# Cross-attention and quantised feed-forward: a ring of eight split tiles, shared memory for centred x, and a cast moved to ScalarE

### What is the reference?

```python
def xattn(x, context, Wq, Wk, Wv, Wo, bo):
    q, k, v = heads(x @ Wq), heads(context @ Wk), heads(context @ Wv)
    attn = softmax(einsum('bihd,bjhd->bhij', q, k) * DH ** -0.5)
    return merge(einsum('bhij,bjhd->bihd', attn, v)) @ Wo + bo

def act_quant(x):
    scale = 127 / clip(max(abs(x), -1), 1e-5)
    return clip(round(x * scale), -128, 127) / scale

def weight_quant(w):
    scale = 1 / clip(mean(abs(w)), 1e-5)
    return clip(round(w * scale), -1, 1) / scale

def bitlinear(x, w):
    return act_quant(x) @ weight_quant(w).T

def ffn(x, w_gate, w_up, w_down):
    g, u = bitlinear(x, w_gate), bitlinear(x, w_up)
    return bitlinear(square(relu(g)) * u, w_down)

x = x + xattn(layernorm(x), ctx, Wq, Wk, Wv, Wo, bo)
x = x + ffn(layernorm(x), w_gate, w_up, w_down)
```

### Which lines change?

The ring of split transposed x has eight places instead of two. Tiles 0 to 6 are split before the first normalising, 7 and 8 in step 0, and the others as the table `SPLIT_IN` says. The centred x is written into the memory of the transposed x. TensorE's loop over tiles 6 to 11 is unrolled. The high part of batch 1's BW is cast by ScalarE, the first group behind ScalarE's step 0, the other two behind its step 1; VectorE still forms the low parts.

```diff
@@ -56,6 +56,7 @@
 WC = 1024
 TAIL = CTX - P // 2
 WARM_UP = 7
+RING = 8
 
 
 def build(nc, x, x_t, ctx_t, wq_t, wk, wv, wo, bo, wg_t, wu_t, wd_t, out):
@@ -68,7 +69,6 @@
 
 
         x_sb = sb("x_sb", [P, TILES, D])
-        xc_sb = sb("xc_sb", [P, TILES, D])
         ctx_sb = sb("ctx_sb", [PC, KC, B * CTX])
         wq_sb = sb("wq_sb", [P, HC, D])
         wk_sb = sb("wk_sb", [PC, KC, INNER])
@@ -91,10 +91,11 @@
         bw_lo = sb("bw_lo", [P, B, PT, D], F32R)
 
         xt_sb = sb("xt_sb", [P, TILES, KD, P])
+        xc_sb = xt_sb[:, :, :, :].rearrange("p t k q -> p t (k q)")
         wq_sum = sb("wq_sum", [P, HC])
         wq_mean = sb("wq_mean", [P, HC])
-        xt_hi = sb("xt_hi", [P, 2, KD, P], F32R)
-        xt_lo = sb("xt_lo", [P, 2, KD, P], F32R)
+        xt_hi = sb("xt_hi", [P, RING, KD, P], F32R)
+        xt_lo = sb("xt_lo", [P, RING, KD, P], F32R)
         expd = sb("expd", [P, 2, ROWS])
         probs = sb("probs", [P, 2, PAD])
         pt_hi = sb("pt_hi", [P, PT, P], F32R)
@@ -300,16 +301,16 @@
                                    inv_sum[:, u, :].rearrange("p (c e) -> p c e", e=2).unsqueeze(3)
                                    .to_broadcast([P, HC, 2, TAIL]), ALU.mult).then_inc(probs_done, 1)
 
-            def split_x(t, u):
-
-                one = bass.ds(t, 1)
-                if after(t, 2):
-                    pool.wait_ge(scores_done, t - 1)
-                pool.tensor_copy(xt_hi[:, u, :, :], xt_sb[:, one, :, :].rearrange("p a k q -> p (a k) q")
-                                 ).then_inc(xt_hi_done, 1)
+            def split_x(t):
+
+                if t >= RING:
+                    pool.wait_ge(scores_done, t - RING + 1)
+                if t % XG == 0:
+                    pool.wait_ge(xt_in[t // XG], 16)
+                pool.tensor_copy(xt_hi[:, t % RING, :, :], xt_sb[:, t, :, :]).then_inc(xt_hi_done, 1)
                 pool.wait_ge(xt_hi_done, t + 1)
-                pool.tensor_tensor(xt_lo[:, u, :, :], xt_sb[:, one, :, :].rearrange("p a k q -> p (a k) q"),
-                                   xt_hi[:, u, :, :].bitcast(F32), ALU.subtract).then_inc(xt_lo_done, 1)
+                pool.tensor_tensor(xt_lo[:, t % RING, :, :], xt_sb[:, t, :, :], xt_hi[:, t % RING, :, :].bitcast(F32),
+                                   ALU.subtract).then_inc(xt_lo_done, 1)
 
             def centre(t):
 
@@ -343,24 +344,21 @@
             def step(t, u):
 
                 normalise(t, u)
-                if inside(t + 3):
-                    split_x(t + 3, 1 - u)
+                for ahead in SPLIT_IN[t]:
+                    split_x(ahead)
                 if after(t, 2):
                     centre(t - 2)
 
-            pool.wait_ge(xt_in[0], 16)
-            split_x(0, 0)
-            split_x(1, 1)
+            SPLIT_IN = ((7, 8), (), (9, 10), (11, 12), (13,), (), (14,), (), (), (), (), (15,), (), (), (), ())
+            for t in range(4):
+                split_x(t)
             invert_std(0)
-            split_x(2, 0)
+            for t in range(4, 7):
+                split_x(t)
             step(0, 0)
-            pool.wait_ge(xt_in[1], 16)
             step(1, 1)
             invert_std(1)
             for t in range(2, TILES + 2):
-                if t == 4:
-                    for g in range(2, NG):
-                        pool.wait_ge(xt_in[g], 16)
                 if t < TILES:
                     step(t, t % 2)
                 else:
@@ -392,6 +390,12 @@
                     act.activation(pt_hi[:, PT_CUT[n], :], pt_ps[n].rearrange("p (k q) -> p k q", q=P),
                                    ACT.Copy).then_inc(pt_hi_done, 1)
 
+            def round_bw(n):
+                b, kt, count, ps = BW_GROUPS[n]
+                act.wait_ge(bw_done, n + 1)
+                act.activation(bw_hi[:, b, kt:kt + count, :].rearrange("p k d -> p (k d)"), ps[:, 0:count * D],
+                               ACT.Copy).then_inc(bw_hi_done, 1)
+
             def exps(t, u):
 
                 act.wait_ge(bias_done, t + 1)
@@ -440,7 +444,10 @@
             exps(0, 0)
             exps(1, 1)
             step(0, 0)
+            round_bw(BG)
             step(1, 1)
+            round_bw(BG + 1)
+            round_bw(BG + 2)
             sum_w(2)
             step(2, 0)
             step(3, 1)
@@ -572,8 +579,9 @@
             def split_bw(n):
                 b, kt, count, ps = BW_GROUPS[n]
                 hi, lo = (m[:, b, kt:kt + count, :].rearrange("p k d -> p (k d)") for m in (bw_hi, bw_lo))
-                dve.wait_ge(bw_done, n + 1)
-                dve.tensor_copy(hi, ps[:, 0:count * D]).then_inc(bw_hi_done, 1)
+                if n < BG:
+                    dve.wait_ge(bw_done, n + 1)
+                    dve.tensor_copy(hi, ps[:, 0:count * D]).then_inc(bw_hi_done, 1)
                 dve.wait_ge(bw_hi_done, n + 1)
                 dve.tensor_tensor(lo, ps[:, 0:count * D], hi.bitcast(F32), ALU.subtract).then_inc(bw_lo_done, 1)
 
@@ -855,7 +863,7 @@
                     for k in range(KD):
                         for right in rights:
                             for s in range(2):
-                                last = pe.matmul(bank[2 * u + s][:, 0:HALF], left[:, u, k, :],
+                                last = pe.matmul(bank[2 * u + s][:, 0:HALF], left[:, t % RING, k, :],
                                                  right[:, u, k, s * HALF:(s + 1) * HALF],
                                                  start=(n == 0), stop=(n == 5))
                             n += 1
@@ -941,9 +949,8 @@
             pe.wait_ge(w_abs1_done, 1)
             pe.matmul(bank[6][:, 0:3], ones[:, :], w_sum[:, 0:3], start=True, stop=True).then_inc(w_sum_done, 1)
             step(5, 1)
-            with pe.Fori(3, 6) as pair:
-                step(2 * pair, 0)
-                step(2 * pair + 1, 1)
+            for t in range(6, 12):
+                step(t, t % 2)
 
             def transpose_xq(t, u):
                 pe.wait_ge(xr_done, t + 1)
```

### What did one profiled run look like?

How to read it: one execution, slowest core, us unless ns; L and a number is a source line. 1 busy time by engine, 2 the same in 40 slices (tenths; PEclk the granted TensorE clock), 3 DMA queues, 4 the chain that set the end, 5 groups by cost and what they waited for, 6 DMA issues and landing times.

```text
span 167.0 us, 3705 instructions
## 1 busy us (share of the span) xinstructions
PE 141.1 (85%) x1044; PEld 112.5 (67%) x1044; DVE 141.1 (85%) x392; ACT 129.4 (77%) x403; POOL 85.6 (51%) x123
## 2 busy tenths in 40 slices
PE   5995969979999999579978994489899999999651
PEld 5984849949999999479867862256555665555530
DVE  0459999988899889987999999987999999999921
ACT  3068598598999999677897966837999999999730
POOL 6050543937788999999684716421342222332220
PEclk9999999999999999999999999959999999999999
DMA  4999997000000000000000000000101011010111
GB/s 125 330 386 386 370 365 270 2 4 0 0 0 2 4 0 0 2 0 0 0 2 4 0 0 0 0 2 0 63 4 63 11 52 63 0 63 0 65 63 63
DMA packets 8334, 11.53 MB, mean 69 GB/s; under 512 B 577, under 2 KB 6914, under 8 KB 8322
## 3 DMA queue, kind: packets, MB, share of 16 engines
q1 hardware_dynamic: 8114, 11.28, 19.8%
q10 hardware_dynamic: 208, 0.12, 0.3%
HBM read 9.29 MB, written 2.10 MB: 68 GB/s over the span
## 4 chain that ended last, share of the span: by engine, by line
PE 26%; DVE 25%; ACT 19%; POOL 17%; issue 10%; ACTq 1%; POOLq 0%; DVEq 0%
ACT g_relu L455 8%; PE bank L858 7%; PE bank L886 6%; ACT hq_t L467 6%; POOL probs L294 4%; PE bank L828 3%; DVE h_amax L731 3%; POOL xt_lo L311 3%; POOL w_sb L331 3%; ACT xq_t L474 3%; DVE neg_max L549 2%; PE bank L906 2%; DVE h_sb L726 2%; PE bank L984 2%; PE bank L871 2%
## 5 line engine op out<-in xcount | busy, mean ns | idle before, releaser
L403 ACT ACTIVATE expd<-bank,exp_bias,rstd 128x77 f32<-128x77 f32 x128 | 51.2, 435 | 2.1 <-DVE exp_bias L559 2.1
L964 PE MATMUL bank<-w_q,xq_t 128*128 128x512 bf16 x128 | 33.7, 388 | 7.6 <-DVE h_sb L726 7.4
L340 POOL TENSOR_SCALAR h_rounded<-h_sb,h_mul 128x1024 f32<-128x1024 f32 x16 | 18.0, 1126 | 40.4 <-DVE h_mul L744 40.4
L403 ACT ACTIVATION_READ_ACCUMULATOR expd<-bank,exp_bias,rstd 128x1 f32 x128 | 28.8, 225 | 0.0
L455 ACT ACTIVATE g_relu<-bank 128x512 f32<-128x512 f32 x32 | 19.0, 593 | 7.1 <-PE bank L964 7.0
L964 PEld LDWEIGHTS bank<-w_q,xq_t 128*128 128x128 bf16 x128 | 10.4, 98 | 20.5 <-DVE h_sb L726 8.6
L294 POOL TENSOR_TENSOR probs<-expd,inv_sum 128x512 f32<-128x512 f32 x16 | 16.8, 1052 | 13.1 <-DVE inv_sum L564 11.6
L726 DVE TENSOR_TENSOR h_sb<-bank,g_sq 128x512 f32<-128x512 f32 x32 | 21.9, 685 | 1.3 <-ACT g_sq L461 1.3
L886 PE MATMUL bank<-bw_hi,pt_hi 128*128 128x256 f32 x80 | 20.4, 290 | 2.9 <-DVE x_sb L584 1.8
L461 ACT ACTIVATE g_sq<-g_relu 128x512 f32<-128x512 f32 x32 | 20.2, 631 | 1.0
L392 ACT ACTIVATE pt_hi<-bank 128x384 fp32r<-128x384 f32 (+1 forms) x32 | 12.2, 435 | 10.6 <-PE bank L871 10.4
(11 more groups left out here) (96 smaller groups left out, 306.4 us busy)
## 6 DMA issues: line engine op xcount, KB each, us to landing
xt_sb<-x_t SPq DMA_DIRECT2D x4, 512.0 KB, 10.2
x_sb<-x SPq DMA_DIRECT2D x8, 256.0 KB, 9.4
out<-x_sb SPq DMA_DIRECT2D x16, 128.0 KB, 1.9
w_sb<-wg_t SPq DMA_DIRECT2D x1, 1024.0 KB, 9.0
w_sb<-wu_t SPq DMA_DIRECT2D x1, 1024.0 KB, 12.1
w_sb<-wd_t SPq DMA_DIRECT2D x1, 1024.0 KB, 14.4
wq_sb<-wq_t SPq DMA_DIRECT2D x1, 512.0 KB, 5.4
wo_sb<-wo SPq DMA_DIRECT2D x1, 512.0 KB
```

What stands on the lines that cost most here:

```text
L340: pool.tensor_scalar(h_rounded[:, u, :], h_sb[:, u, :], h_mul[:, u:u + 1], MAGIC, ALU.mult, ALU.add).then_inc(hr_done, 1)
L403: last = act.activation(expd[:, u, h * CTX:(h + 1) * CTX], ps[:, col:col + CTX], ACT.Exp, bias=exp_bias[:, u, h:h + 1], scale=rstd[:, bass ...
L964: last = pe.matmul(bank[2 * f + m][:, :], xq_t[:, u, k, :], w_q[:, 2 * m + k, f * HF:(f + 1) * HF], start=(k == 0), stop=(k == KD - 1))
```

### What were the times without the change?

| | |
|---|---|
| median of 3 executions | 170.72 us (169.14 to 170.84) |
| the profiled execution's own time | 168.9 us |
| its span in the trace | 167.0 us |
| PE busy | 141.1 us (85%) |
| DVE busy | 141.1 us (85%) |
| ACT busy | 129.4 us (77%) |
| POOL busy | 85.6 us (51%) |

### Did it help?

New time over old: 1.026, so slower.

The changed kernel is slower: the ratio of its time to the kernel before is 1.026, with a 95% interval of 1.0217 to 1.0302. The median of its four executions is 173.7 us, and that of the kernel before, run beside it, 169.93 us; one of the four took 351.83 us. In the profiled executions the span grew from 167.0 to 170.3 us, and the execution's own time from 168.9 to 172.92, as the part of it outside the span grew too, from 1.9 to 2.6 us.

A forecast was written before the change was run, and what follows sets the result against it. It took the first two attention steps (batch 1's BW through one PSUM bank) and GpSimd's middle steps to decide. 170.72 + 4.2 - 2.1 = 172.8 us, stated as 172.7, range 170.5 to 174.6.

The forecast's parts named there:

- The waits named: First two attention steps: ScalarE's casts queue behind each step's exponentials; VectorE stands still before the low probabilities and the maxima.
- the second cast: ScalarE, step 1: waits for tile 3's exponentials, which ended at 35.68 us before and would now end near 36.6.
- The transposes of tile 1: TensorE, behind the first cast on ScalarE: would move by about 1 us.
- the casts taken off VectorE: First two attention steps: 1.45 us of casts leaving VectorE lie inside its new waiting and give nothing.
- The size of the late start: Attention of tile 1 would begin at about 40.0 us against 35.81, 4.2 us late.
- the third product and the two bias matmuls behind it: TensorE, ahead of attention of tile 1: priced at the earlier length, 33.56 to 34.78 us, or 1.2.
- The strongest case against: Steps before tile 6: better packing wins back about half of the 4.2 us, ending at 170.7 us; no separate chance given.
- What the ring gives back: Middle steps: splits leave GpSimd's steps, returning about 1.75 us, or 2.1 us with the unrolled TensorE loop.
- the next limit: Stretch 62.5 to 76.7 us: with GpSimd out of the way VectorE limits, busy for 12.45 of 14.20 us.
- the unrolled loop: TensorE's loop in the middle steps: may add a few tenths of a us to the 1.75 us gain.
- The sum: Whole kernel: 170.72 + 4.2 - 2.1 = 172.8 us, predicted as 172.7 us.

### Why the prediction's direction held, and which of its terms were off

The main cause of the slower time is the place of ScalarE's casts: they stand behind the exponentials of a whole tile, and batch 1's BW, the attention of tile 1 and everything after it wait for them. At the transposes of tile 2 the changed kernel is 6.37 us late: about 4.0 of this is the waiting, and 2.35 is TensorE's clock, which fell behind its own wait for those casts. With only the cast moved, and no ring, the kernel took 175.19 us against 169.37, a ratio of 1.032; with only the ring, 168.5 us, a ratio of 0.991. The whole change measured 1.026.

Point by point:

- **The waits named.** The prediction said that the second cast would begin near 36.6 us behind tile 3's exponentials; it began at 36.22. The transposes of tile 1, forecast about 1 us late, were 0.68 late. VectorE stood still three times for ScalarE, 1.20 + 4.25 + 1.78 = 7.2 us (the last of these mostly for the third product on TensorE, for which ScalarE itself waited 2.89). This is more than the casts taken off VectorE, 0.68 + 0.68 + 0.42 = 1.78 us in the trace before and not the 1.45 of the prediction, so they gave nothing, as was said. With the second cast moved ahead of those exponentials, still on ScalarE, the ratio fell from 1.026 to 1.003. So most of the loss is the order of ScalarE's queue; the ring alone, with the casts on VectorE, is still 1.2% faster than that. The Trainium skill (TensorE: Matmul & The Clock Gate, section "Architectural detail: the array is 16× 32×32, not 1× 128×128") calls ScalarE and VectorE strict first-in, first-out; the trace agrees, with a cast that was ready near 32.06 us and ran at 36.22.
- **The size of the late start was the step that failed.** The prediction put it at 4.2 us; at the transposes of tile 2 it was 6.37. The chain of waits alone is about what was worked out: with TensorE's waits filled by useless matmuls, the step from tile 1 to tile 2 takes 9.81 us against 6.46 before, and with the 0.68 us lost ahead of it that makes 4.0. What was missing is TensorE's clock. TensorE waited 3.31 us and then 1.03, the granted clock fell from 1.00 to half, 2.4 to 1.2 GHz, and two pieces of work ran slow: the third product and the two bias matmuls behind it, 1.2 us in the prediction, took 2.1 (37.63 to 39.7), and the attention of tile 1 took 3.32 against 1.86. The same step then takes 12.16 us in the changed kernel run beside the filled one, 2.35 more (12.15 in its first profile). The prediction priced these matmuls at their length of before, although it had itself forecast that TensorE would stand idle. The Trainium skill (TensorE: Matmul & The Clock Gate, section "HAM oscillation — how this bites in real kernels") describes this pattern for waits on transfers, a wait between bursts of matmuls after which the next burst starts at half the clock; the granted clock of 0.51 from 40.70 to 44.04 us agrees, though the wait here is for VectorE. With the cast alone moved, the third product behind the same wait of 3.31 us still took 0.64 us, as before the change, and the clock fell behind it: the attention of tile 1 took 3.34 us.
- **Nothing won back in the next steps.** The strongest case against was that half of the late start would be recovered before tile 6. It was not: the delay was 6.37, 6.38 and 6.39 us at tiles 2, 4 and 6, with TensorE busy for all of the 17.96 us from 44.04 to 62.00.
- **What the ring gives back.** The prediction said about 2.1 us, with VectorE as the next limit. Between tiles 6 and 11 the changed kernel won back 2.76 us, and the ring alone 2.74; with the ring alone VectorE is busy for 13.02 of the 13.23 us from tile 8 to tile 11, and GpSimd, which held these steps before with 15.48 of 15.72 us, for 12.08. The limit was right and the size a little low: the prediction took VectorE's work in this stretch as given, 12.45 us of the 14.20 that it looked at, and over all 15.72 us that rule gives 15.72 - 13.90 = 1.82; but VectorE had only 13.04 us of work there in the changed kernel, with 41 instructions in the stretch instead of 45, and the stretch took 13.25, 2.47 less. The few tenths that the prediction adds for the unrolled loop rest on no row, and no run parts them from the rest.
- **The sum.** 4.2 - 2.1 = 2.1 us was forecast, 172.7 us with the rounding; in the trace it is 6.37 - 2.76 = 3.6 us at tile 15, and by the ratio 0.026 x 169.93 = 4.4. Both terms were too small, by 2.2 and 0.7 us, and the miss of the first is the larger. They have opposite signs, so the errors cancelled in part, and that the forecast of 172.7 lies as near to 173.7 as it does owes something to luck. A third term was not in the sum at all: the time outside the span grew by 0.7 us in the profiled executions (1.9 to 2.6). The time stayed in the range of 170.5 to 174.6.

Three things stay open. The ring alone gains 2.5 us of span in its profiled execution but 1.5 us by the ratio; 0.8 of this is time outside the span (2.7 us against 1.9). With only the cast moved that time stayed at 1.9 us, and with the whole change and TensorE's waits filled it was 1.8; what makes it grow, no run shows. Which of the ring, the set-up splits, the shared memory and the unrolled loop carries the gain was not taken apart. And the clock's 2.35 us rest on one traced execution with the waits filled and two of the changed kernel without.

### What carries over to other kernels?

Before a small operation is moved to an engine that is less busy, look at what stands ahead of it in that engine's queue at the moment its input is ready: here 0.6 us of work waited 4 us behind eight exponentials, and one line's place in the queue was worth 2.3% of the kernel. When a change makes TensorE wait in the middle of a dense stretch, work out the matmuls behind the wait at half the clock as well: here that was 2.35 us. And a buffer that lets work be done early pays only up to the next engine's limit, which the busy times of the stretch showed here in advance, if roughly: 1.82 us by them, 2.47 measured.

### What did the runs show of the hardware that was not expected?

- The clock could fall behind quite short waits. With the second cast early, TensorE waited 0.71 us and later 1.98 us, and then ran attention of tile 1 at 0.50. With only the long wait filled, waits of 0.71, 0.15 and 1.02 us were left, and the clock fell to 0.52 from 40.3 us on, in the middle of the attention. The kernel before has a wait of 1.07 us at the same place and kept 1.00, so the length of one wait does not tell whether the clock falls.
- The clock differed between executions over the same work. In the profile with only the cast moved it was at 0.66 between 15 and 20 us, during the set-up, which that kernel shares with the kernel before, whose profile shows 1.00 there; tile 0's transposes began 0.97 us later.
- Matmuls that nothing uses, put into TensorE's waits, made the kernel faster: 170.72 us against 173.87 for the changed kernel on the same chip.
